# The encoded tokens kept in DRAM for the residual sum, in a state-space convolution block

### What is the reference?

```python
# conv block; x is (32, 64, 32, 32), L = 1024 tokens, D_MODEL = 512
u = _gn(x).reshape(32, 64, L)
h = einsum('bdl,de->ble', u, W_enc) + b_enc              # the encoded tokens
K = 2.0 * einsum('dn,dnl->dl', Cc * Bd, vand).real       # 32 taps per channel
y = irfft(rfft(z) * rfft(K))[..., :L] + D[:, None] * z   # z is h with its axes swapped
g = gelu(y) @ W_glu + b_glu                              # 512 -> 1024
g = g[..., :512] * sigmoid(g[..., 512:])
h = layernorm(h + g, ln_gamma, ln_beta)                  # h is wanted a second time
out = h @ W_dec + b_dec
x = x + out
```

### What does the change do?

The encoded tokens go from `zs` to a DRAM tensor `z_d` (`keep`, on SyncE's queue, 0.5 MB each, twice per chunk of channels, ahead of that half's window copies), and ScalarE's queue fetches them back tile by tile (`fetch`, 256 KB each) into `zr`, issued one tile ahead of the tile that adds them. `again` and its bank are gone; the bank serves the first encoding as a second one. The sum is now kept at true size: the factor SC moves into the scale of the sigmoid. The normalized input `u` has one buffer in place of two, and the loads and normalizations of the next input stand later in the `body`.

```diff
-    G, TP, EP, RP, D = bank[0:4], bank[4], bank[5], bank[6], bank[7]
+    G, TP, EP, D = bank[0:4], bank[4], bank[5:7], bank[7]
...
+                def keep(G0, par, c, b):
+                    hold(sp, s.sp_passed, s.e_sb, NP * G0 + NT * c + 2 * b + 2)
+                    if c == 0 and b == 0 and (not isinstance(G0, int) or G0 >= 2):
+                        hold(sp, s.sp_passed, s.s_ready, NP * (G0 - 1))
+                    at = slice(L * b, L * b + L)
+                    sp.dma_start(z_d[par, c, :, at], t.zs[:, at]).then_inc(stash[b], 16)
+
-                def body(g, more):
+                def body(g, par, more):
+                    for c in range(CH):
+                        for b in range(GB):
+                            keep(g + 1, 1 - par, c, b)
+                            windows(g + 1, c, b)
                     if more:
                         load(g + 2, 0)
-                    for c in range(CH):
-                        for b in range(GB):
-                            windows(g + 1, c, b)
-                    if more:
                         load(g + 2, 1)
...
-                    after(pe, s.e_sb, NP * G0 + k)
+                    after(pe, s.e_sb, NP * G0 + k - 1)
...
-                def again(g, par, n):
-                    j, m = n // CH, n % CH
-                    after(pe, s.s_ready, NP * g + n)
-                    rhs = t.u[:, par, BK * j:BK * j + BK]
-                    pe.matmul(RP, w.enc_hi[:, P * m:P * m + P], rhs, start=True, stop=False)
-                    pe.matmul(RP, w.enc_lo[:, P * m:P * m + P], rhs, start=False, stop=True).then_inc(s.r_ps, 1)
...
+                        after(act, stash[n // 2], 16 * (CH * G0 + c))
+                    act.activation(t.zs[:, BK * n:BK * n + BK], EP[n % 2], ACT.Identity, scale=1.0 / SC, bias=w.benc[:, c:c + 1]).then_inc(s.e_sb, 1)
...
+                def fetch(g, par, n):
+                    j, m = n // CH, n % CH
+                    act.wait_ge(stash[j // 2], 16 * (CH * g + m + 1))
+                    act.dma_start(t.zr[:, n % 2, :], z_d[par, m, :, BK * j:BK * j + BK]).then_inc(zr_in[n % 2], 16)
...
+                        if this and n < NP - 1:
+                            fetch(g, par, n + 1)
+                        elif nxt:
+                            if n == NP - 1:
+                                fetch(g + 1, 1 - par, 0)
...
-                    link(dve.tensor_scalar(th, th, 0.5, 0.5, ALU.mult, ALU.add))
+                    link(dve.tensor_scalar(th, th, 0.5 / SC, 0.5 / SC, ALU.mult, ALU.add))
...
-                    dve.wait_ge(s.r_ps, NP * g + n + 1)
+                    dve.wait_ge(zr_in[n % 2], 16 * (NP // 2 * g + n // 2 + 1))
                     after(dve, s.dec_ps, NP * g + n - 1)
-                    dve.scalar_tensor_tensor(out=t.sv[:, n % 2, :], in0=RP, scalar=w.bencs[:, m:m + 1], in1=th,
-                                             op0=ALU.add, op1=ALU.add).then_inc(s.s_ready, 1)
+                    dve.tensor_tensor(t.sv[:, n % 2, :], th, t.zr[:, n % 2, :], ALU.add).then_inc(s.s_ready, 1)
...
-                            if n == 0:
-                                normalize(g + 1, 1 - par, 1)
...
-                            if more and n == 13:
-                                normalize(g + 2, par, 0)
+                            if more and n in (13, 15):
+                                normalize(g + 2, par, n // 15)
```

More of the change, by code:

```diff
@@ L333, in _ @@
                 dve.tensor_scalar(w.bglu[:, 0:CH], w.bglu[:, 0:CH], SC, None, ALU.mult)
-                dve.tensor_scalar(w.bencs[:, :], w.benc[:, :], SC, None, ALU.mult)
                 dve.tensor_scalar(w.bglu[:, CH:2 * CH], w.bglu[:, CH:2 * CH], 0.5, None, ALU.mult)
@@ L346, in _, with conv @@
                 link(dve.tensor_tensor(w.bdec[0:C, :], bank[3][0:C, 0:1], t.bdec0[0:C, :], ALU.add))
-def conv(nc, i, w, bank, t_d):
-    G, TP, EP, RP, D = bank[0:4], bank[4], bank[5], bank[6], bank[7]
+def conv(nc, i, w, bank, t_d, z_d):
+    G, TP, EP, D = bank[0:4], bank[4], bank[5:7], bank[7]
     NP = CH * NT
@@ L356, in conv @@
         t = alloc(nc, ctx, "conv", dict(
-            xin=([C, L], F32), xo=([C, 2, BK], F32), u=([P, 2, GT], F16), zs=([P, GT], F32), zt=([P, GB, Q, K1], F32),
+            xin=([C, L], F32), xo=([C, 2, BK], F32), u=([P, GT], F16), zs=([P, GT], F32), zt=([P, GB, Q, K1], F32),
             za=([P, GB, Q, K1], F32), zb=([P, GB, Q, K1], F32), zo=([P, Q, NBLK], F32), y=([P, GT], F32),
             hi=([P, 2, CH, GT], F16), lo=([P, 2, CH, GT], F16), th=([P, 2, BK], F32), sv=([P, 2, BK], F32),
-            sq=([P, 2, BK], F32), dv=([P, L], F32), rm=([P, L], F32)))
+            sq=([P, 2, BK], F32), zr=([P, 2, BK], F32), dv=([P, L], F32), rm=([P, L], F32)))
         dec, v, rs, msq = t.dv[0:C, :], t.dv[C + Q:P, :], t.rm[0:C, :], t.rm[C + Q:P, 0:BK]
         s = sems(nc, ctx, "conv", "x_in xo_in0 xo_in1 nrm u_ready e_ps e_sb blank tr win00 win01 win02 win03 win10 win11 win12 win13 tp_ps gelu_done y_ready hi_ready "
-                          "lo_ready gate_ps glu_ps r_ps th_ready gs s_ready sq_ready dec_ps msq_ready v_ready ln rs_ready mul t_ready t_out passed sp_passed pool_passed")
-        xo_in = [s.xo_in0, s.xo_in1]
+                          "lo_ready gate_ps glu_ps stash0 stash1 zr_in0 zr_in1 th_ready gs s_ready sq_ready dec_ps msq_ready v_ready ln rs_ready mul t_ready t_out passed sp_passed pool_passed")
+        xo_in, stash, zr_in = [s.xo_in0, s.xo_in1], [s.stash0, s.stash1], [s.zr_in0, s.zr_in1]
         win = [[s.win00, s.win01, s.win02, s.win03], [s.win10, s.win11, s.win12, s.win13]]
@@ L401, in _ @@
                 load(0, 1)
-                body(-1, True)
-                body(0, True)
+                body(-1, 1, True)
+                body(0, 0, True)
                 with sp.Fori(1, GN // 2 - 1) as it:
                     for e in range(2):
-                        body(it * 2 + (e - 1), True)
-                body(GN - 3, True)
-                body(GN - 2, False)
+                        body(it * 2 + (e - 1), 1 - e, True)
+                body(GN - 3, 1, True)
+                body(GN - 2, 0, False)
             @block.tensor
@@ L415, in encode @@
                         after(pe, s.u_ready, GB * G0 + n // 2 + 1)
-                    after(pe, s.e_sb, NP * G0 + k)
-                    rhs = t.u[:, par, BK * n:BK * n + BK]
+                    after(pe, s.e_sb, NP * G0 + k - 1)
+                    rhs = t.u[:, BK * n:BK * n + BK]
                     c = k // NT
-                    pe.matmul(EP, w.enc_hi[:, P * c:P * c + P], rhs, start=True, stop=False)
-                    pe.matmul(EP, w.enc_lo[:, P * c:P * c + P], rhs, start=False, stop=True).then_inc(s.e_ps, 1)
+                    pe.matmul(EP[n % 2], w.enc_hi[:, P * c:P * c + P], rhs, start=True, stop=False)
+                    pe.matmul(EP[n % 2], w.enc_lo[:, P * c:P * c + P], rhs, start=False, stop=True).then_inc(s.e_ps, 1)
                 def toeplitz(G0, k):
@@ L496, in body @@
                         if this:
-                            again(g, par, n)
                             if n >= 1:
@@ L519, in z_out @@
                         after(act, s.tr, 8 * G0 + 2 * (c - 1) + n // 2 + 1)
-                    act.activation(t.zs[:, BK * n:BK * n + BK], EP, ACT.Identity, scale=1.0 / SC, bias=w.benc[:, c:c + 1]).then_inc(s.e_sb, 1)
+                        after(act, stash[n // 2], 16 * (CH * G0 + c))
+                    act.activation(t.zs[:, BK * n:BK * n + BK], EP[n % 2], ACT.Identity, scale=1.0 / SC, bias=w.benc[:, c:c + 1]).then_inc(s.e_sb, 1)
                 def gelu(G0, k):
@@ L550, in mean_square @@
                     at = BK * (j % 2)
-                    act.activation(dec[:, at:at + BK], D[0:C, :], ACT.Copy, scale=1.0 / SC)
+                    act.activation(dec[:, at:at + BK], D[0:C, :], ACT.Copy)
                     act.activation(msq, D[C:C + Q, :], ACT.Square).then_inc(s.msq_ready, 1)
@@ L557, in deviation @@
                     after(act, s.mul, GB * g + e)
-                    act.activation(v, v, ACT.Ln, scale=1.0 / (SC * SC), bias=w.lneps[C + Q:P, :]).then_inc(s.ln, 1)
+                    act.activation(v, v, ACT.Ln, bias=w.lneps[C + Q:P, :]).then_inc(s.ln, 1)
                     act.wait_ge(s.ln, GB * g + e + 1)
@@ L636, in normalize @@
                     dve.wait_ge(s.x_in, 16 * (GB * G0 + e + 1))
[L637 to L640, removed]
+                    after(dve, s.e_ps, NP * G0 - 2 * (1 - e))
                     x, tok = t.xin[:, :], slice(L * e, L * e + L)
@@ L644, in normalize @@
                     link(dve.tensor_scalar(x, x, sc, sh, ALU.mult, ALU.add))
-                    link(dve.tensor_scalar(t.u[0:C, par, tok], x, YSC, None, ALU.mult))
-                    dve.scalar_tensor_tensor(out=t.u[C:P, par, tok], in0=x, scalar=YSC, in1=t.u[0:C, par, tok],
+                    link(dve.tensor_scalar(t.u[0:C, tok], x, YSC, None, ALU.mult))
```

(7 more changed lines are left out.)

### What did one profiled run look like?

The page is one execution under the profiler, slowest core; times in us unless marked ns, Lnnn a source line. Parts: engine busy times, 40 slices in busy tenths (PEclk is TensorE's granted clock), DMA queues, the critical chain, the costliest instruction groups (busy, mean ns, idle before and its releaser), DMA issues. The chain is left out here.

```text
span 4935.1 us, 114471 instructions
## 1 busy us (share of the span) xinstructions
PE 3973.6 (81%) x47102; PEld 2011.1 (41%) x47102; DVE 2561.7 (52%) x3415; ACT 1820.9 (37%) x3298; POOL 118.6 (2%) x185
## 2 busy tenths in 40 slices
PE   1499999999999999999994555579999998655554
PEld 0244344444444444444431254456665664223232
DVE  6355555555555555555532742258888885411111
ACT  0234444434444444444432500034554454333332
POOL 0000000000000000000001200000000000000000
PEclk9699999999999999999997755579999999855555
DMA  6332222323322322223203300000000000000000
GB/s 120 87 76 65 67 67 63 82 66 70 70 68 65 80 65 67 67 62 83 66 20 67 79 3 5 5 11 9 9 9 13 9 9 5 0 2 15 17 17 17
DMA packets 99362, 218.70 MB, mean 44 GB/s; under 512 B 42939, under 2 KB 51267, under 8 KB 98979
## 3 DMA queue, kind: packets, MB, share of 16 engines
q1 hardware_dynamic: 92003, 193.60, 17.5%
q0 software_dynamic: 6976, 19.29, 1.5%
HBM read 49.09 MB, written 25.37 MB: 15 GB/s over the span
## 5 line engine op out<-in xcount | busy, mean ns | idle before, releaser
L449 PE MATMUL ps<-conv_hi,cw_glu_hi 128*128 128x512 f16 x2048 | 781.4, 382 | 5.2 <-DVE conv_lo L665 5.2
L450 PE MATMUL ps<-conv_lo,cw_glu_hi 128*128 128x512 f16 x2048 | 777.7, 380 | 0.0
L451 PE MATMUL ps<-conv_hi,cw_glu_lo 128*128 128x512 f16 x2048 | 777.7, 380 | 0.0
L1683 PE MATMUL ps<-rn_yx,fw_vw 128*32 128x32 f32 x4096 | 331.4, 252 | 315.7 <-ACT rn_yx L1694 313.5
L675 DVE SCALAR_TENSOR_TENSOR conv_th<-ps,cw_bglu,conv_th 128x512 f32<-128x512 f32 x256 | 192.3, 751 | 482.7 <-PE ps L451 481.6
L1683 PEld LDWEIGHTS ps<-rn_yx,fw_vw 128*32 128x32 f32 x4096 | 193.5, 141 | 453.6 <-ACT rn_yx L1694 451.3
L449 PEld LDWEIGHTS ps<-conv_hi,cw_glu_hi 128*128 128x128 f16 x2048 | 199.9, 98 | 429.3 <-issue 151.8
L538 ACT ACTIVATE conv_th<-ps,cw_bglu 128x512 f32<-128x512 f32 x256 | 175.7, 686 | 526.2 <-PE ps L451 526.2
L1694 ACT ACTIVATE rn_yx<-ps 64x32 f32<-64x32 f32 x1024 | 195.6, 191 | 426.2 <-PE ps L1683 426.0
L434 PE MATMUL ps<-conv_zb,cw_toep 64*32 64x64 f32 x8192 | 287.2, 219 | 53.2 <-DMA conv_za<-conv_zt 47.6
L434 PEld LDWEIGHTS ps<-conv_zb,cw_toep 64*32 64x32 f32 x8192 | 245.7, 107 | 162.6 <-issue 162.6
(11 more groups left out here) (332 smaller groups left out, 6398.1 us busy)
## 6 DMA issues: line engine op xcount, KB each, us to landing
conv_zb<-conv_zt SPq DMA_DIRECT2D x256, 132.0 KB, 2.4
conv_za<-conv_zt SPq DMA_DIRECT2D x256, 132.0 KB, 2.4
conv_zb<-conv_zt SPq DMA_DIRECT2D x256, 131.9 KB, 2.4
conv_za<-conv_zt SPq DMA_DIRECT2D x256, 131.9 KB, 2.4
prep_xall<-in_x_dram SPq DMA_DIRECT2D x8, 1024.0 KB, 29.9
conv_xin<-in_x_dram SPq DMA_DIRECT2D x32, 256.0 KB, 3.4
conv_xo<-in_x_dram POOLq DMA_DIRECT2D x64, 128.0 KB, 2.6
conv_tokens<-conv_xo POOLq DMA_DIRECT2D x64, 128.0 KB, 2.4
```

Of the source, the lines that this page charges most:

```text
L449: pe.matmul(o, w.glu_hi[:, k, col], t.hi[:, par, k, tok], start=(k == 0), stop=False)
L450: pe.matmul(o, w.glu_hi[:, k, col], t.lo[:, par, k, tok], start=False, stop=False)
L451: mm = pe.matmul(o, w.glu_lo[:, k, col], t.hi[:, par, k, tok], start=False, stop=(k == CH - 1))
L1683: mm = pe.matmul(ps[k:k + Q, n % 8, 0:B], f.vw[:, k:k + Q], t.yx[:, n, :], start=True, stop=True)
```

### How long did it take before?

| what | value |
|---|---|
| time, median of 3 runs | 4945.15 us |
| time of the profiled execution | 4936.58 us |
| its span | 4935.1 us |
| TensorE matmul, busy | 3973.6 us (81%) |
| VectorE, busy | 2561.7 us (52%) |
| ScalarE, busy | 1820.9 us (37%) |
| moved by DMA in all | 218.70 MB, mean 44 GB/s |

### What did the forecast say?

The prediction took TensorE to set the pace in the convolution, busy 1975 of 2000 us. It summed 4945 - 110 (second encodings) - 30 (encode waits) + 12 (first-group stores) to about 4817 us, range 4797 to 4842.

### Did it help?

The edit cost 2.6% of the run time.

After the change the kernel takes 5071.98 us (median; 5063.69 to 5081.34), before it 4944.69 us with the runs added since; the ratio is 1.0256, 95% interval 1.0234 to 1.0278.

What follows compares the result with a forecast made beforehand.

Steps and rivals of the forecast that it cites:

- what the removed matmuls are worth: TensorE in the convolution: dropping two 512-column matmuls per tile, about 0.43 us a pair, saves about 110 us over 256 tiles.
- the second bank: Neighbouring first encodes on TensorE: with two banks nearly all waits for ScalarE to empty the bank go, about 30 us.
- the fetch comes in time: Residual fetches for VectorE's addition: issued more than a tile (about 9 us) ahead, 256 KB landing in 3.3 us, so no wait.
- The strongest way to the other side: Fetches share transfer engines with window bursts and stores; 0.7 us wait per tile returns 180 us, about 4995 us; slower: 0.04.
- it fits: Added DMA traffic per group: some 40 us of transfer at 214 GB/s in about 150 us, mean now near 70 GB/s.
- the stores cost only in the first group: SyncE's queue, first group: 0.5 MB stores ahead of window copies, about 2.5 us each, four times, about 12 us back.

### Why the kernel got slower where a gain of 128 us was predicted

**The main cause.** A group of two images is convolved in four chunks of 128 channels, 64 chunks in all, and 16 copies on SyncE's queue make the shifted windows that a chunk's convolution reads. Before the change the last copy of a chunk landed only 0.3 to 2.2 us before its use (median 0.8). The change puts a store into the same queue between them and fetches onto the same transfer engines, the set of copies takes 15.3 us in place of 12.4, and TensorE waits 3.1 us in every chunk: its waits for them rise from 47.6 to 242.7 us, and the idle stretches cost clock besides. Taking the traffic away shows it: with the fetches cut to 64 bytes the kernel took 4868.93 us (ratio to before 0.9862), with only the stores moved ahead of the copies 4938.01 us (1.0009), with both 4808.79 us (0.9741), against 5071.98 us (1.0256) with neither. Per chunk the fetches are 1.9 us of the wait, the place of the store 1.0 us, and the cover lost with the removed work, measured alone, 0.3 us. In time the two edits are worth 195 us (0.0394 x 4939) and 122 us (0.0247 x 4939) one by one and 254 us together. That they give less than their sum fits the clock, which was at 1.00 with the fetches cut and at 0.99 with the stores moved: the first edit made already restores most of it.

**Right: what the removed matmuls are worth.** The prediction took 110 us for the second encodings, two matmuls in each of 256 tiles. Removed alone they gave 92 us, and the waits for window copies rose by 18 us (47.6 to 65.8), which is the difference.

**Right: the second bank.** About 30 us of waits of neighbouring encodes were to go; none is recorded any more. With both edits the kernel is 130 us faster than before, which the removal (92 us) and about 31 us of such waits nearly make up. The bank was not tried alone.

**Right, but beside the point: the fetch comes in time.** The residual was expected to be there when VectorE wants it, and VectorE's waits from 500 to 2500 us name no fetch. The strongest way to the other side was told as VectorE waiting 0.7 us per tile for its fetch, and 4995 us; that never happened, and the kernel took even longer. It named the right contention, of fetches with window bursts, and the wrong victim: the copies wait, not the fetches.

**Wrong: "it fits", by mean bandwidth.** This is the step that failed. The 8 MB per group were set against a mean of 70 GB/s and bursts of 214, and put at nothing outside the first group. But the copies of a chunk are one such burst, 12 us long, between one chunk's convolution and the next; in it there was no room. Nor did 214 GB/s show what the transfer engines could take besides: it is about the rate at which SyncE issues such copies, 132 KB every 0.63 us. In a burst after the change the rate was 231 GB/s and the DMA share 0.84, and the copies of the second kind (one column shifted) took 3.7 us to land, 2.6 us without the fetches. The Trainium skill, page "DMA: Bandwidth & Descriptors", section "Issuing engines are not separate DMA queues", says that transfers issued by different engines run on the same 16 DMA engines and interleave. The trace agrees: fetches from ScalarE's queue lengthened the landing of SyncE's copies by 1.1 us, without sharing their queue.

**Wrong: the stores cost only in the first group.** About 12 us were allowed for them there, on the ground that elsewhere TensorE's work hides the copies. It hid them with almost nothing to spare, and the trace before shows it: in the chunk shown the last copy landed at 1239.4 us and was used at 1240.4, and most chunks had less. The recorded waits of that line from 500 to 2500 us, 1.1 us in 4 of at most 0.3 us, said the same: a wait that is sometimes barely there has no slack. In the first group the allowance was too large: from 130 to 260 us the waits for copies are 45.6 us before and 51.8 us after the change, 6 us more. Its working did not add up either: four times 2.5 us is 10, and the group has eight such stores, two per chunk.

**Not foreseen: the clock.** From the changed kernel to the one with both edits the end of the convolution block moves by 248 us in the profiled executions (2761 to 2513 us). The waits for copies differ by 173 us (242.7 against 69.7); the other 75 us are put down to the slower clock. Filling the waits gives the same figure: with 194 us of useless matmuls ahead of them the kernel ran at 4985.27 us and a granted clock of 1.00, the changed one at 0.96, its block ended 68 us earlier, and 7 us more work had been added than waits taken away. After a wait of 3.6 us the trace has 2.2 us at 0.50, the 1.2 GHz level, and 3.6 us at 0.86. The Trainium skill, page "TensorE: Matmul & The Clock Gate", section "What's actually happening", puts it so that "the default state is throttled, and activity releases the throttle"; by that rule idling lowers the clock after it, and the trace agrees.

**Open.** Whether the fetches cost the same if issued only between two bursts was not tried, nor whether the fetch costs by its bytes or by its 128 rows of 2 KB. No kernel with the whole fetches in it was faster than the one before: with the stores ahead of the copies it came level (ratio 1.0009).

### What carries over to other kernels?

Before adding DMA traffic, look for the transfer that is wanted soonest after its issue, and measure its slack as last landing against first use; the mean rate over a group says nothing about it, and a line of tiny waits for DMA in a steady loop means that the slack is used up. Issue what is ready early ahead of such a transfer in its queue, which here took 1.0 us of 3.1 off each wait. That is not enough where another queue is busy at the same time: the fetches, on a queue of their own, were the larger part. Where TensorE idles regularly for a few microseconds, count the slow stretch behind each wait as well as the wait.

### What did the runs show of the hardware?

- Adding 194 us of matmuls into waits made a kernel 79 us faster (ratio 1.0256 to 1.0097), with the granted clock at 1.00 instead of 0.96; 68 us of it lie in the block with the waits. With waits of 2.1 us per chunk (at most 3.4) the clock was 0.99, with waits of 1.2 us (at most 2.9) it was 1.00, with 3.1 us (at most 4.3) 0.96.
- Fetches of 256 KB on ScalarE's queue lengthened the landing of 132 KB copies on SyncE's queue from 2.6 to 3.7 us, while landing themselves in 3.4 to 3.5 us, as long as a 256 KB load of the input took before the change (3.4): the cost shows in another transfer's line.
- A store of 512 KB between the copies in one queue delayed the issue of the last copy by about 1 us (9.9 to 11.0 us from first to last issue) and left its landing as it was.
